# A graph input of four tiles: the order of its rows in memory, and a second queue for half of it

## What was changed

In memory, the four tiles of a core's `x` are stored in the order 0, 2, 1, 3, so that tiles 0 and 2 form its first 512 KB and tiles 1 and 3 its second. SP issues the loads of tiles 0 and 2, and ACT those of tiles 1 and 3 on its own queue, after the bias and ahead of its first table load. Each tile keeps its place on the chip and its semaphore. The general path reads the two halves with one load each.

```diff
     def general_attention(nc, A, x2, ident, sb, pb, sem):
-    x_v = A["x"].rearrange("(t p) d -> p t d", p=P)
+    x_v = A["x"].rearrange("(q s p) d -> q p s d", p=P, q=OT)
...
-            sp.dma_start(xg[:], x_v).then_inc(x_in, 16)
+            for q in range(OT):
+                sp.dma_start(xg[:, q::OT, :], x_v[q]).then_inc(x_in, 16)
...
+    def x_tile(t):
+        at = (t % 2) * RT // 2 + t // 2
+        return A["x"][at * P:(at + 1) * P]
+
     def sync_program(sp):
...
-        for t in range(RT):
-            sp.dma_start(X[:, t, :], A["x"][t * P:(t + 1) * P]).then_inc(x_in[t], 16)
+        for t in range(0, RT, 2):
+            sp.dma_start(X[:, t, :], x_tile(t)).then_inc(x_in[t], 16)
         sp.dma_start(ctxp[:], A["ctxp"]).then_inc(ctx_in, 16)
...
         act.dma_start(b1[:], A["b_both"][D:2 * D].rearrange("(o d) -> o d", o=1)).then_inc(b_in, 16)
+        for t in range(1, RT, 2):
+            act.dma_start(X[:, t, :], x_tile(t)).then_inc(x_in[t], 16)
         act.wait_ge(cols_set, 1)
         warm(ACT.Exp)
...
-            "x": rolled(rolled(i["x"][g], 0), 1),
+            "x": rolled(rolled(i["x"][g], 0), 1).reshape(RT // 2, 2, P, N).transpose(1, 0, 2, 3).reshape(N, N),
```

More of the change, by code:

```diff
@@ L141, in _ @@
             pe.wait_ge(v_ready, 1)
-            pe.wait_ge(x_in, 32)
+            pe.wait_ge(x_in, 48)
             for l in range(2):
@@ L221, in _ @@
             dve.sem_inc(v_ready, 1)
-            dve.wait_ge(x_in, 32)
+            dve.wait_ge(x_in, 48)
             for t in range(RT):
```

## What the kernel has to compute

```python
MASK_VAL = -10000000000.0

def gat_layer(x, adj, W, a_self, a_neigh, b):
    feat = jnp.einsum('nf,hfo->hno', x, W)
    attn_self = jnp.einsum('hno,ho->hn', feat, a_self)
    attn_neigh = jnp.einsum('hno,ho->hn', feat, a_neigh)
    e = attn_self[:, :, None] + attn_neigh[:, None, :]
    e = jax.nn.leaky_relu(e, 0.2)
    e = e + MASK_VAL * (1.0 - adj)[None, :, :]
    alpha = jax.nn.softmax(e, axis=-1)
    out = jnp.einsum('hnm,hmo->hno', alpha, feat) + b[:, None, :]
    out = jnp.transpose(out, (1, 0, 2)).reshape(out.shape[1], -1)
    return jax.nn.elu(out)

def bitlinear(x, w):
    s = 127.0 / jnp.clip(jnp.max(jnp.abs(x), axis=-1, keepdims=True), 1e-05)
    xq = jnp.clip(jnp.round(x * s), -128.0, 127.0) / s
    ws = 1.0 / jnp.clip(jnp.mean(jnp.abs(w)), 1e-05)
    wq = jnp.clip(jnp.round(w * ws), -1.0, 1.0) / ws
    return jnp.einsum('bsd,fd->bsf', xq, wq)

def reference(x, ctx, ...):                     # x (4, 512, 512), ctx (4, 512, 128)
    adj = layernorm(x)
    h = gat_layer(ctx, adj, W0, a_self0, a_neigh0, b0)
    x = x + gat_layer(h, adj, W1, a_self1, a_neigh1, b1)
    h = silu(bitlinear(layernorm(x), W1_ff))    # 512 -> 2048
    return x + bitlinear(h, W2_ff)              # 2048 -> 512
```

## The kernel as it stood

| | |
|---|---|
| median of 3 runs | 61.5 us (61.22 to 61.75) |
| the profiled execution | 61.24 us |
| its span on the slowest core | 59.8 us |
| spans of the cores | 58.9 to 59.8 us |
| PE, ACT, DVE, POOL busy | 84%, 69%, 64%, 59% |
| read from memory | 11.02 MB |
| the main queue: packets, share of 16 DMA engines | 4176, 60.8% |
| loads of `x`, issue to landing (least, median, most) | 2.7, 4.3, 6.2 us |

### Profiler output for the unedited kernel

The page is one execution under the profiler, slowest core; times in us unless marked ns, Lnnn a source line. Parts: engine busy times, 40 slices in busy tenths (PEclk is TensorE's granted clock), DMA queues, the critical chain, the costliest instruction groups (busy, mean ns, idle before and its releaser), DMA issues.

```text
span 59.8 us, 833 instructions; the slowest of 8 cores (58.9 to 59.8 us)
## 1 busy us (share of the span) xinstructions
PE 50.1 (84%) x236; PEld 23.9 (40%) x240; DVE 38.3 (64%) x79; ACT 41.4 (69%) x67; POOL 35.0 (59%) x61
## 2 busy tenths in 40 slices
PE   0999999998789999994798889499996999999100
PEld 0344566476444443342334244144543574443000
DVE  3263260009999489987899598799699889325500
ACT  1818758951999399399799915999999999700000
POOL 4720039999987887630598899988299880000000
PEclk9999999999999999999999999999999999999999
DMA  0690999999989999999999998500000000000450
GB/s 0 189 300 27 227 325 326 292 319 327 315 308 367 312 353 286 315 308 345 361 290 348 353 301 281 209 11 0 0 0 0 0 5 0 16 0 11 171 174 22
DMA packets 4332, 11.66 MB, mean 195 GB/s; under 512 B 481, under 2 KB 481, under 8 KB 4322
## 3 DMA queue, kind: packets, MB, share of 16 engines
q1 hardware_dynamic: 4176, 11.28, 60.8%
q10 hardware_dynamic: 146, 0.26, 1.2%
HBM read 11.02 MB, written 0.52 MB: 193 GB/s over the span
## 4 chain that ended last, share of the span: by engine, by line
PE 43%; ACT 15%; issue 13%; POOL 12%; DVE 10%; POOLq 0%; DVEq 0%; ACTq 0%
PE bank_pair L789 12%; PE bank_pair L683 11%; PE bank_pair L726 6%; ACT hidden L963 5%; PE bank_pair L776 4%; POOL w1q L639 4%; ACT w2q L911 4%; PE bank_pair L712 3%; PE bank_pair L702 3%; POOL x_rstd L616 3%; PE bank_pair L687 3%; POOL x_absmax_ln L622 3%; ACT h_rounded L970 2%; ACT w2q L916 2%; DVE elu_exp_first L1066 1%
## 5 line engine op out<-in xcount | busy, mean ns | idle before, releaser
L683 PE MATMUL bank_pair<-clock_fill 128*128 128x512 bf16 x65 | 18.8, 418 | 1.5 <-DVE clock_fill L1182 1.4
L683 PEld LDWEIGHTS bank_pair<-clock_fill 128*128 128x128 bf16 x68 | 6.9, 107 | 8.6 <-issue 2.8
L769 PE MATMUL bank_pair<-w1q,xqT 128*128 128x512 bf16 x32 | 7.4, 378 | 1.4 <-ACT hidden L963 0.8
L1060 DVE TENSOR_REDUCE w_sums<-ff_raw 128x1 f32<-128x1024 f32 (+1 forms) x8 | 8.0, 1011 | 0.7 <-DMA ff_raw<-in_ff 0.6
L726 PE MATMUL bank_pair<-w,hT 128*128 128x512 f32 x16 | 7.1, 597 | 0.5 <-DVE hT L1067 0.5
L639 POOL TENSOR_SCALAR w1q<-ff_raw,w_scale 128x1024 int16<-128x1024 f32 x5 | 5.6, 1122 | 3.2 <-DVE w_scale L1120 3.2
L789 PE MATMUL bank_pair<-w2q,hqT 128*128 128x512 bf16 x31 | 6.9, 379 | 0.1
L572 POOL TENSOR_TENSOR hidden<-x_graph 128x2048 f32<-128x2048 f32 x1 | 3.6, 3602 | 5.1 <-DMA x_graph<-in_x 5.1
L566 POOL TENSOR_TENSOR hidden<-hidden 128x1024 f32<-128x1024 f32 (+8 forms) x9 | 6.1, 682 | 0.7
L963 ACT ACTIVATE hidden<-bank_pair,x_dequant 128x1024 f32<-128x1024 f32 x4 | 4.2, 1111 | 2.0 <-POOL x_dequant L624 2.0
L1037 DVE MAX8 top<-x_graph 128x8 f32<-128x512 f32 x4 | 2.8, 696 | 4.4 <-DMA x_graph<-in_x 4.3
(11 more groups left out here) (103 smaller groups left out, 81.5 us busy)
## 6 DMA issues: line engine op xcount, KB each, us to landing
ff_raw<-in_ff SPq DMA_DIRECT2D x14, 512.0 KB, 15.8
w<-in_w SPq DMA_DIRECT2D x5, 256.0 KB, 9.8
x_graph<-in_x SPq DMA_DIRECT2D x4, 256.0 KB, 4.3
ff_raw<-in_ff SPq DMA_DIRECT2D x4, 256.0 KB, 16.4
ctx<-in_ctxp SPq DMA_DIRECT2D x1, 266.0 KB, 6.4
out<-result SPq DMA_DIRECT2D x1, 256.0 KB, 2.8
out<-result ACTq DMA_DIRECT2D x1, 256.0 KB, 3.3
b<-in_b ACTq DMA_DIRECT2D x1, 2.0 KB
```

Of the source, the lines that this page charges most:

```text
L683: nc.tensor.matmul(unused, fill[:, 0:P], fill[:], start=True, stop=True)
L769: last = nc.tensor.matmul(ps_1[t][f], xqT[:, t, kc, :], w1q[:, f, kc, :], start=(kc == 0), stop=(kc == KD - 1))
L1060: nc.vector.tensor_reduce(wsums[:, i, n:n + 1], stretch(raw, i, n), AX.X, ALU.add, apply_absolute_value=True).then_inc(summed[i], 1)
```

## Measured

Run time went up by 3.8%.

The changed kernel is slower: 64.51 us median of 6 runs (63.42 to 65.71) against 61.24 us (60.89 to 61.75), a ratio of 1.038 with an interval of 1.032 to 1.044.

A forecast was written before the change was run, and what follows sets the result against it. The prediction took the loads of x, with a pause in them, to bound the start and, through the same queue, the middle; a stream 1.2 us earlier gave 61.5 - 1.2 = 60.3 us, range 59.3 to 61.6 us.

The forecast's parts named there:

- The pause after the first 512 KB: Loads of x, 4.5 to 5.5 us: nothing moves as the second half is first read; delays would run side by side.
- Tile 1 may come near 5 us: Load of x's second tile: may land later than before, near 5 us instead of by about 4.2 us.
- The start is bound by the loads of `x`: Kernel start: the loads of x set its pace, and the middle's too, through the same queue.
- tiles 2 and 3 come 2 us earlier: Last two tiles of x: there by 6 us instead of 7.16 and 8.36 us, some 2 us earlier.
- an earlier stream gives 1.2 us to the end: First feed-forward weight's last sum and scale: paced by the load stream, which comes 1.2 us earlier and shortens the end equally.
- The strongest way to a slower end: Early loads of x: the pause belongs to the engines, holding up tiles 0 and 1 by 1 us or more; 62.2 us.
- ACT's table load, later by some 0.86 us, costs nothing: ACT's start: table load begins at 2.15 us, some 0.86 us later, yet ends before the first sign at 4.3 us.

The follow-up runs named there:

- second profile: The changed kernel run again, unchanged, on another chip: 64.14 us (4 runs), against 61.27 us there for the kernel before.

## Afterwards

### Why the prediction was wrong

The main cause: the second tile of `x` (tile 1), which PE needs early to find each row's largest neighbour, lands late because its load now shares the 16 DMA engines with what SP's queue moves at the same time. DVE took it up at 5.8 to 7.3 us; before, it was done with it by about 5.5 us. With SP held back until that tile had landed, and all else as in the change, it was taken up by 4.8 us. With the split over two queues alone the kernel took 1.040 times the kernel before (1.016 to 1.065). With the order in memory alone it took 63.15 us against 63.42 us. The wait also cost some cores half of PE's clock for about 3 us; filling it with matmuls took back some 40% to 50% of the loss, by the medians on two chips.

- *The pause after the first 512 KB comes from reading the second half, and reading both halves at once hides it.* In the kernel before, its slowest core moves nothing from 4.5 to 5.5 us. This step failed first. The changed kernel's slowest core again moves only 94 and 8 GB/s in the two halves of that stretch. With the order in memory alone the pause changed shape on four cores of eight and time did not move. Nor is the pause what made tile 1 late: core 1 of the changed kernel never moves less than 126 GB/s in 0.5 us between 2.0 and 7.5 us, and takes tile 1 up at 6.05 us. What the pause is stays open.
- *Tile 1 may come near 5 us.* It is taken up at 5.8 to 7.3 us. The prediction counted the pause and put the sharing at nothing: by 7.3 us the slowest core had moved 1.04 MB, the size of all of `x`, but 0.71 MB of it on SP's queue, 0.19 MB more than SP's two tiles. With one queue the four tiles of `x` stand ahead of everything else; with two, the context and what follows on SP's queue move beside tile 1. The Trainium skill says in "DMA: Bandwidth & Descriptors", section "Issuing engines are not separate DMA queues", that transfers started by different engines run on the same 16 DMA engines and interleave, and that starting them from several saves only issue time. The trace agrees: 0.71 MB and 0.33 MB in the same 5.8 us, and in the first 10 us 1.99 MB on the median core against 1.93 MB before.
- *The start is bound by the loads of `x`, and tiles 2 and 3 come 2 us earlier.* In the kernel before, the chain that ended last on the slowest core holds no wait for `x`: it runs through PE's own work from 1.37 us on, so those 2 us had little to give (the next point has the numbers). Nor did they come. Tile 2 may lie there, but DVE takes tiles in order and reaches it behind tile 1. Tile 3 is the second load on ACT's queue and is taken up at 8.6 to 10.0 us, against 8.1 to 8.6 us before; PE never waits for it, and on all eight cores the chain that ended last goes through the load of tile 1 alone.
- *The last sum of the first feed-forward weight and the scale made from it are paced by the stream, so an earlier stream gives 1.2 us to the end.* This term was too large even had the pause gone. In the kernel before, that sum waited for its load 0.59 us on the slowest core and 0.36 us on one other; on the remaining six it followed the attention's result within 0.1 us. And the attention itself had little to gain from earlier tiles 2 and 3: between its two pairs of bias matmuls PE has 3.25 us of work of its own, and in the kernel before the two starts lay 3.26 to 3.78 us apart, 3.40 us on the slowest core. From these numbers an estimate of the gain is 0.15 us and 0.59 us, some 0.7 us on the slowest core; no run shows it. In the changed kernel the attention is the later of the two. On core 2, the slowest core before, the second attention layer started 1.37 us later (18.06 us against 16.69 us), the 0.59 us of waiting were gone, and the scale was ready 0.69 us later (29.60 us against 28.91 us).
- *The strongest way to a slower end: both halves read first hold up the early tiles by 1 us or more, then 62.2 us.* Right in kind for tile 1, but it had only a chance of 0.09. It blamed the pause and not the shared engines, tile 0 was not held up (taken up at 3.5 to 4.3 us, 3.4 to 4.2 us before), and it lacked the clock. On the slowest core PE stood idle 2.33 us for tile 1, ran at half its clock from about 9 us (1.2 GHz instead of 2.4 GHz), needed 1.91 us instead of 1.02 us for two bias matmuls, and ended at 62.5 us where a typical core ended at 60.4 us. The time is that of the slowest of eight cores, so one core that falls is enough. With five more matmuls on a constant tile to fill the gap, the kernel took 62.77 us against 64.14 us for the change and 61.27 us for the kernel before on the same chip: 1.37 us of 2.87 us came back, and no core was at half clock in the first 20 us.
- *ACT's table load, later by some 0.86 us, costs nothing.* This held: on the slowest core it runs from 2.12 to 3.40 us, and the first sign starts at 4.75 us behind its `MAX8`.

### What to carry to other kernels

Before a load is moved to a second queue, ask what the first queue moves at that moment: the engines are shared, so the moved load gives up its place in the order of need, and if a tile needed early is moved, it becomes the late one. A second queue beside one that was already kept full brought little bandwidth here (1.99 MB against 1.93 MB in 10 us). Before a gain is put at the full length of a pause, look at how long each engine that waits for it has work of its own. Where PE's clock is held up by filler matmuls sized to a known wait, a longer wait can cost twice, and on eight cores the one that falls sets the time.

### What the runs showed of the hardware

The same idle time does not always cost the clock. PE was at half after waits of 2.33 us (core 7 of the changed kernel) and 2.63 us (core 5 of its second profile), but not after 2.32 us on core 0 of that second profile, nor after 2.34 us on core 5 of the kernel with the split alone. A shorter wait can cost it too: on core 0 of the changed kernel PE stood idle from 7.03 to 8.92 us, 1.89 us, and its clock was at half from 8.4 us; on core 4, after 1.82 us, it stayed full.

Also unexpected: with SP's stream held back until 4.42 us, the kernel took only 63.87 us against 63.42 us (one run), so the start of the weight stream had more slack than the second tile of `x`. And the stretch of almost no transfers does not lie at one place: before the change it is 0 to 8 GB/s in the window from 5.0 to 5.5 us on six cores, while core 0 moves 275 GB/s in that window and 16 and 20 GB/s in the ones from 4.0 and 5.5 us.
